# Down projections in halves behind W3, one exclusive or per digit, counted groups without a closing matmul, three counts per word

**Trace summary.** The page is one execution under the profiler, slowest core; times in us unless marked ns, Lnnn a source line. Parts: engine busy times, 40 slices in busy tenths (PEclk is TensorE's granted clock), DMA queues, the critical chain, the costliest instruction groups (busy, mean ns, idle before and its releaser), DMA issues.

```text
span 843.3 us, 14814 instructions
## 1 busy us (share of the span) xinstructions
PE 709.8 (84%) x2859; PEld 406.8 (48%) x2859; DVE 433.1 (51%) x1285; ACT 349.3 (41%) x724; POOL 480.5 (57%) x518
## 2 busy tenths in 40 slices
PE   4989975677779879789887998897998998998993
PEld 2667661233334334344443564464465465465672
DVE  6567875667676776767415025115215215215366
ACT  1433438957675746465133322321331332231710
POOL 4000005757777777677776657777777775777100
PEclk9989997999999999999999999999999999999998
DMA  8211123323333333333552323333333332336404
GB/s 254 78 50 51 58 80 88 107 74 103 107 105 104 101 106 104 94 104 106 182 156 77 86 70 103 103 94 107 103 97 94 104 100 78 101 101 88 39 1 152
DMA packets 47768, 82.45 MB, mean 98 GB/s; under 512 B 14287, under 2 KB 31712, under 8 KB 47712
## 3 DMA queue, kind: packets, MB, share of 16 engines
q0 software_dynamic: 23040, 62.95, 27.7%
q1 hardware_dynamic: 22272, 15.15, 5.9%
q10 hardware_dynamic: 2400, 3.67, 1.3%
HBM read 71.72 MB, written 9.75 MB: 97 GB/s over the span
## 4 chain that ended last, share of the span: by engine, by line
PE 53%; DVE 15%; issue 12%; POOL 7%; DVEq 7%; ACT 2%; DMA 2%; SPq 0%; POOLq 0%; ACTq 0%
PE BIG L841 16%; PE AG L947 8%; POOL ring L598 7%; PE SM L892 7%; PE BIG L985 6%; DVE oh_key L1326 5%; PE BIG L802 4%; PE SM L1016 3%; PE AG L813 2%; DVEq L1326 2%; PE SM L813 2%; PE BIG L783 2%; DVE onehot L1354 2%; DVE X L1434 1%; DMA ring<-message_table,rows 1%
## 5 line engine op out<-in xcount | busy, mean ns | idle before, releaser
L598 POOL DMA_INDIRECT ring<-message_table,rows x480 | 470.9, 981 | 302.0 <-issue 263.1
L1326 DVE TENSOR_SCALAR oh_key<-iota,lists 128x400 f16 x572 | 160.6, 341 | 67.0 <-issue 33.2
L985 PE MATMUL BIG<-oh_key,oh_row 128*128 x572 | 125.3, 345 | 49.2 <-DVE oh_key L1326 16.0
L947 PE MATMUL AG<-ring,onehot 128*128 x564 | 143.2, 386 | 24.1 <-DVE onehot L1354 6.7
L682 ACT ACTIVATE oh_row<-iota,lists 128x128 f32 x320 | 102.2, 389 | 35.5 <-issue 19.5
L947 PEld LDWEIGHTS AG<-ring,onehot 128*128 x564 | 64.1, 114 | 95.8 <-issue 69.4
L985 PEld LDWEIGHTS BIG<-oh_key,oh_row 128*128 x572 | 56.0, 98 | 111.5 <-issue 93.9
L1354 DVE TENSOR_TENSOR onehot<-dst,iota_b 128x512 f16 x141 | 59.3, 426 | 78.7 <-PE AG L947 52.1
L892 PE MATMUL SM<-half_b,late 128*128 128x256 f32 x400 | 91.7, 381 | 0.9 <-ACT late L753 0.9
L841 PE MATMUL BIG<-fT,half_a 128*128 128x512 f32 (+1 forms) x192 | 85.7, 600 | 3.6 <-ACT fT L748 3.6
L892 PEld LDWEIGHTS SM<-half_b,late 128*128 128x128 f32 x400 | 75.0, 190 | 16.8 <-issue 5.7
(11 more groups left out here) (191 smaller groups left out, 654.3 us busy)
## 6 DMA issues: line engine op xcount, KB each, us to landing
ring<-message_table,rows POOLq DMA_INDIRECT x480
message_table<-late SPq DMA_DIRECT2D x10, 512.0 KB, 3.5
out<-X SPq DMA_DIRECT2D x24, 128.0 KB
X<-in_x SPq DMA_DIRECT2D x5, 512.0 KB, 6.6
half_a<-in_f ACTq DMA_DIRECT2D x1, 1024.0 KB, 7.8
half_b<-in_f ACTq DMA_DIRECT2D x1, 1024.0 KB, 5.7
message_table<-late SPq DMA_DIRECT2D x2, 384.0 KB, 2.9
half_a<-in_w_ih_t ACTq DMA_DIRECT2D x1, 768.0 KB, 5.5
```

The costliest lines, as they stand in the source:

```text
L598: nc.gpsimd.indirect_dma_start(ring[:, to * W:(to + 1) * W], None, table, bass.IndirectOffsetOnAxis(ap=rows4[:, k:k + 1], axis=0)).then_in ...
L947: mm = nc.tensor.matmul(AG[b % 2][:, :], tile_of(hots, j), rows[:, 2 * j * W:2 * (j + 1) * W].bitcast(F16), start=not more and j == 0, sto ...
L985: mm = nc.tensor.matmul(b[:, 0:GC], rows[:, 2 * j * P:2 * (j + 1) * P].bitcast(F16), keys[:, 2 * j * GC:2 * (j + 1) * GC].bitcast(F16), st ...
L1326: last = nc.vector.tensor_scalar(ones_of[:, j, :], iota16[:, :], key4[:, j:j + 1], float(-g * GC), ALU.subtract, ALU.is_equal)
```

**Old kernel.**

| quantity | before |
|---|---|
| median of 3 runs | 845.06 us (839.83 to 848.34) |
| profiled execution | 845.12 us |
| its span | 843.3 us |
| TensorE matmul busy | 709.8 us (84%) |
| GpSimd busy | 480.5 us (57%) |
| VectorE busy | 433.1 us (51%) |
| ScalarE busy | 349.3 us (41%) |
| mean granted TensorE clock | 0.971 |
| the chain that ended last | PE 53%, DVE 15%, issue 12%, POOL 7%, DVEq 7% |

**Reference program.**

```python
S = feat[src]                                     # feat = layernorm(x)
def edge_nn(x, W, b):
    h = relu(x @ W.T + b)
    return relu(h @ W.T + b)
for r in range(2):
    msgs = where((rel == r)[:, None], edge_nn(S, W_rel[r], b_rel[r]), msgs)
agg = segment_sum(msgs, dst, num_segments=3125)
i, f, g, o = split(agg @ W_ih.T + b_ih + b_hh, 4, axis=-1)
hn = sigmoid(o) * tanh(sigmoid(i) * tanh(g))
h = relu(relu(hn @ W1.T + b1) @ W2.T + b2)
x = x + (h @ W3.T + b3)
n = layernorm(x)
weights = n @ wr + br                             # top_k picks the rows
y = (gelu(sel @ w1 + b1) @ w2 + b2) * w_sel       # sel = the picked rows of n
x = x + n + (y at the picked rows, else 0)
```

**Change tried.**

- The closing matmul of each of the 64 count groups is gone. ScalarE, which copies a group out, waits for the count of visits instead; the number is kept in a register.
- The plan words hold three counts of 8 bits each, where they held two, both for count groups and for the visits of blocks. TensorE reads the parts out of a word in the middle of the first visit.
- Hot blocks 0 to 3 had one visit of a quad that belonged to none of their edges; they and block 4 now have one matmul with zeros to open the bank. Ring positions of quads and rows are carried in registers and no longer computed from a counter.
- Down projections are placed as single halves, some of them behind W3; those of the last two super-blocks are in three parts, and the last super-block's results are added per block.
- The residual add is a step of its own ahead of the norm.
- A digit round forms the next candidates from a prepared base by one exclusive or; the digits come out already shifted.
- The order (`AHEAD`, `bundles()`) is new.

```diff
-    PACK = 3 if HG % 3 == 0 else 2
+    PACK = 3
+    TRIO = 3
+    WORDS = -(-HG // PACK)
...
-    AHEAD = (1, 1, 2, 2, 3, 3, 4, 4, 4, 8, 11, 15, 20, 30, 32, 37, 46, 47, 56, 62, 64, 67, 70, 72, 73,
-             74, 74, 74, 75, 76, 78, 78, 78, 80, 80, 82, 82, 82, 83, 83, 86, 86, 87, 87, 87, 88, 90, 90, 91, 91)
+    AHEAD = (0, 0, 0, 0, 0, 0, 0, 1, 2, 5, 9, 17, 20, 31, 33, 35, 48, 48, 57, 67, 69, 72, 73, 73, 76, 76, 76, 77,
+             78, 79, 81, 83, 83, 83, 83, 85, 86, 86, 86, 86, 89, 90, 91, 91, 91, 91, 93, 94, 94, 94)
...
+        def filled(*key):
+            n = at[("big",) + key]
+            return n + 1 - sum(1 for item in big_items[:n] if item[0] == "counts")
+
+        def down_parts(s):
+            cuts = (0, HC // 2, HC) if s < NS - 2 else (0, 3, 6, HC)
+            return [range(a, z) for a, z in zip(cuts, cuts[1:])]
...
-                    if b and 1 <= i <= PIECES:
-                        bundle.append(("dense", (b - 1, i - 1)))
-                    if b and i == PIECES + 2:
+                    if b and 2 <= i < PIECES + 2:
+                        bundle.append(("dense", (b - 1, i - 2)))
+                    if b and i == PIECES + 3:
...
+            def halves(s, *pieces):
+                return [("down", (s, j, h)) for j, h in pieces if s >= 0]
+            fixed += [[(kind, 0)] for kind in ("aggT", "gates", "W1", "W2", "W3")]
             for s in range(NS - 1):
-                fixed.append([("aggT", s)] + downs(s - 1, 0) + [("gates", s)] + downs(s - 1, 1))
-                fixed.append([("W1", s)] + downs(s - 1, 2) + [("W2", s)] + downs(s - 1, 3) + [("W3", s)])
+                if s:
+                    fixed.append([("aggT", s)] + halves(s - 1, (0, 0)) + [("gates", s)] + halves(s - 1, (0, 1), (1, 0)))
+                    fixed.append([("W1", s)] + halves(s - 1, (1, 1)) + [("W2", s), ("W3", s)] +
+                                 halves(s - 1, (2, 0), (2, 1), (3, 0)))
                 if s < NS - 2:
-                    fixed.append([("n2T", s)] + hidden(s, 0, HC // 2))
+                    fixed.append([("n2T", s)] + halves(s - 1, (3, 1)) + hidden(s, 0, HC // 2))
                     fixed.append(hidden(s, HC // 2, HC))
             y, z = NS - 2, NS - 1
-            fixed.append([("n2T", y)])
-            fixed.append([("aggT", z)] + hidden(y, 0, 1) + [("gates", z)] + hidden(y, 1, 3))
-            fixed.append([("W1", z)] + hidden(y, 3, 4) + [("W2", z)] + hidden(y, 4, 5) + [("W3", z)] + hidden(y, 5, HC))
-            fixed.append([("n2T", z)])
-            tail = [[x] for x in downs(y, 0, 1, 2, 3)]
-            fixed.append(tail.pop(0))
-            tail += [hidden(z, 0, HC // 2), hidden(z, HC // 2, HC)] + [[x] for x in downs(z, *range(blocks(z)))]
+            fixed.append([("n2T", y)] + halves(y - 1, (3, 1)))
+            fixed.append([("aggT", z), ("gates", z)] + hidden(y, 0, 2))
+            fixed.append([("W1", z)] + hidden(y, 2, 3) + [("W2", z), ("W3", z)] + hidden(y, 3, 6))
+            fixed.append([("n2T", z)] + hidden(y, 6, 7))
+            tail = [hidden(y, 7, 8)] + [[x] for x in downs(y, *range(blocks(y)))] + [hidden(z, c, c + 1) for c in range(HC)]
             for r in range(ROUNDS):
                 fixed.append([("pick", r)] + tail.pop(0))
-            fixed.append([("ties", 0)] + [x for bundle in tail for x in bundle])
+            tail = [x for bundle in tail for x in bundle]
+            fixed.append(tail[:3] + [("ties", 0)] + tail[3:] + downs(z, *range(blocks(z))))
...
+                    vector_steps.append(("residual", s))
...
-                    if (kind, s) == ("pick", ROUNDS - 4):
-                        vector_steps.append(("add0", NS - 2))
...
-                more = (word >> 8) + (word & (BYTE - 1))
+                parts = [act.snap((word >> (8 * k)) & (BYTE - 1), min_val=0, max_val=BYTE - 1) for k in range(PACK)]
+                for k, m in enumerate(parts):
+                    parts_of[w * PACK + k] = m
+                more = sum(parts[1:], parts[0])
                 with act.If(more > 0):
                     with act.Fori(0, more):
                         make_rows()
...
-                    b = big("counts", s)
+                    b = BIG[at[("big", "counts", s)] % 4]
+                    act.reg_mov(visits_done, act.snap(visits_done, min_val=1, max_val=HG * QP + HG + KR) + parts_of[s] + 1)
+                    act.wait_ge(hot_used[1], visits_done)
+                    act.sem_inc(rows_seen, 1)
...
+                for c in down_parts(s)[h]:
...
-            pe.sem_inc(released, RQ)
+            pe.sem_inc(released, RQ - 1)
...
-            def visit(b, more):
+            def visit(b, more, meanwhile=None):
                 pe.wait_ge(oh_ready, seen)
-                if more or b == 0:
-                    pe.wait_ge(landed, quads_in if more else 1)
-                quad = pe.snap(quads_in, min_val=2, max_val=NB * QP)
-                at_quad = pe.snap(((quad if more else quad - 1) % RQ) * (8 * W), min_val=0, max_val=(RQ - 1) * 8 * W)
+                if more:
+                    pe.wait_ge(landed, quads_in)
+                at_quad = pe.snap(next_quad if more else this_quad, min_val=0, max_val=(RQ - 1) * 8 * W,
+                                  guaranteed_mod_val=0, out_of_modulus=8 * W)
...
+                    if j == 1 and meanwhile:
+                        meanwhile()
...
+                    pe.reg_mov(this_quad, at_quad)
+                    pe.reg_mov(next_quad, (at_quad + 8 * W) % (RQ * 8 * W))
 
             def segment(b, rest):
 
                 if not rest:
-                    blocks_of[b] = pe.value_load(plan[0:1, 7, b:b + 1], min_val=0, max_val=BYTE * BYTE - 1)
+                    if b % TRIO == 0:
+                        blocks_of[b // TRIO] = pe.value_load(plan[0:1, 7, b // TRIO:b // TRIO + 1], min_val=0,
+                                                             max_val=BYTE ** TRIO - 1)
                     if b >= 2:
                         pe.wait_ge(agg_done, b - 1)
-                    visit(b, False)
-                more = blocks_of[b] & (BYTE - 1) if rest else blocks_of[b] >> 8
+
+                    def parts():
+                        m = pe.snap((blocks_of[b // TRIO] >> (8 * (b % TRIO))) & (BYTE - 1), min_val=0, max_val=BYTE - 1)
+                        parts_of[b, True] = pe.snap(m >> 1, min_val=0, max_val=BYTE - 1)
+                        parts_of[b, False] = pe.snap((m + 1) >> 1, min_val=0, max_val=BYTE - 1)
+                    if b > HOT:
+                        visit(b, False, parts)
+                    else:
+                        nc.tensor.matmul(AG[b % 2][:, :], zeros[:, 0:P], zeros[:, 0:1].broadcast_to([P, W]), start=True, stop=False,
+                                         skip_group_check=True)
+                        parts()
+                more = parts_of[b, rest]
...
-                row = pe.snap(rows_in, min_val=2, max_val=HG * QP + 1)
-                at_rows = pe.snap(((row if more else row - 1) % RR) * (8 * P), min_val=0, max_val=(RR - 1) * 8 * P)
+                at_rows = pe.snap(next_row if more else this_row, min_val=0, max_val=(RR - 1) * 8 * P,
...
+                            mm.then_inc(hot_used[0], 1)
+                            meanwhile()
+                    if h or not meanwhile:
+                        mm.then_inc(hot_used[h], 1)
                 pe.reg_add(hot_seen, hot_seen, 1)
                 pe.reg_mov(key_at, (at_keys + 8 * GC) % (KR * 8 * GC))
                 if more:
                     pe.reg_add(rows_in, rows_in, 1)
+                    pe.reg_mov(this_row, at_rows)
+                    pe.reg_mov(next_row, (at_rows + 8 * P) % (RR * 8 * P))
 
             def count(g):
 
                 if g % PACK == 0:
                     groups_of[g // PACK] = pe.value_load(plan[0:1, 1, g // PACK:g // PACK + 1], min_val=0,
                                                          max_val=BYTE ** PACK - 1)
-                more = (groups_of[g // PACK] >> (8 * (g % PACK))) & (BYTE - 1)
+
+                def part():
+                    parts_of[g] = pe.snap((groups_of[g // PACK] >> (8 * (g % PACK))) & (BYTE - 1), min_val=0,
+                                          max_val=BYTE - 1)
                 b = big("counts", g)
-                count_visit(g, b, False)
-                with pe.If(more > 0):
-                    with pe.Fori(0, more):
+                count_visit(g, b, False, part)
+                with pe.If(parts_of[g] > 0):
+                    with pe.Fori(0, parts_of[g]):
                         count_visit(g, b, True)
-                nc.tensor.matmul(b[:, 0:2], zeros[:, 0:P], zeros[:, 0:2], start=False, stop=True,
-                                 skip_group_check=True).then_inc(big_full, 1)
...
+                def packed(row, n, out):
+                    words = -(-n // 3)
+                    second, third = -(-(n - 1) // 3), -(-(n - 2) // 3)
+                    w = pn[:, 0, 0:words]
```

(119 more changed lines are left out.)

31 lines of the change are left out of this document (13 added, 18 removed).

**Estimate beforehand.** The prediction saw no engine full while counting, the gather queue being nearest to a limit (181 of 190 us). It took 17 us off counting and 4 off the tail: 845 - 17 - 4 = 824 us, range 808 to 839.

**After the run.** Slower: a run takes 1.6% more time than it did.

The change made the kernel slower: 857.89 us (856.09 to 858.96, 10 runs) against 843.6 us (839.83 to 848.34, 10 runs). The ratio is 1.0163, 95% interval 1.0139 to 1.0187, so about 14 us. The forecast was 824 us, range 808 to 839.

A forecast was written before the change was run, and what follows sets the result against it.

The forecast's parts named there:

- The new order frees gather slots earlier: Counting, 140 to 330 us: block 4 opens after two count groups, not four; with issue worth 9 us.
- The gather queue allows 17 us and not much more: Counting, 140 to 330 us: 145 gathers at about 1.25 us need 181 of 190 us, forbidding much more than 17 us.
- 17 us in the counting stage from closing matmuls (5), empty visits (3), and issue and earlier slots (9): 140 to 330 us: 64 closing matmuls, four empty visits, plan-word arithmetic and loads, and slot waits shrink, partly hidden: 17 us.
- The tail, 4 us net: F1 chunks moved behind last W3 save 2 us, seven digit rounds about 2.5; most comes back behind the ties; 4 net.
- The rival: VectorE delays block closings and stalls gathers some 20 us beyond the gains: 856 us; slower by over 1% had chance 0.05.

**Why the prediction was wrong.**

The forecast was 824 us, faster with a chance of 0.84; measured were 857.9 us, 14 us slower than the 843.6 us of before.

**The main cause.** In the new order table, the visits of block 9's second part and of block 10 stand behind the last dense product of the counting. The ring of eight gathered quads stays full, and GpSimd waits 20.8 us between 402 and 423 us. With these three entries alone put back the changed kernel took 848.9 us, and with the whole old table, the rest of the change kept, 844.1 us (ratio to before 0.9994, 0.9972 to 1.0017). So the table is the whole loss, and three of its entries are 9 of the 14 us; how the other 5 divide among the rest of the entries wasn't separated. It costs through the gather queue: TensorE waits 21.9 us for gathers with the new table and 11.3 us with the old one. With only three of four gathers per quad the new table is 1.5 us slower than the old one in place of 13.8, though the ring is then full for up to 25.8 us at a time. How large the cost is depends on the rest of the kernel: in the kernel before, the same three entries moved alone made a wait of 18.4 us and cost 3.1 us.

**The new order frees gather slots earlier.** This is the step that gave the forecast the wrong sign. I looked at the first entries of the table (block 4 opens after two count groups, not four) and did not follow the later ones, where the order goes the other way. The early part did what was said: the wait of 6.74 us ahead of 180 us is gone. But the queue then waited 8.40 us ahead of 293 us (1.04 us before), 4.21 us ahead of 352 us (3.07 us before) and 20.79 us ahead of 423 us. By 402 us both kernels had issued the same 204 gathers.

**The gather queue allows 17 us and not much more.** I used the queue as a bound for the counting stage only, where 181 of 190 us were its minimum. The kernel's 480 gathers at 1.25 us are 600 us, and they took 650 us from 133 to 783 us. So from the first gather to the last there were 50 us of slack at most, and what TensorE saves there can end the gathers earlier only as fewer waits of the queue.

**17 us in the counting stage from closing matmuls (5), empty visits (3), and issue and earlier slots (9).** This term of the sum failed too: it was about 0. With the old table the stretch from first to last count matmul took 280.3 us against 279.7 us, and the queue did not swallow a gain there: with three of four gathers per quad it is 280.0 us against 279.2 us. Putting a zero matmul of two columns back into each of the 64 groups cost 0.45 us. The profile's 0.17 us for each was a duration, not a time in which TensorE kept something else from running: where a dense matmul follows at once, its row starts 0.02 to 0.04 us after theirs. The prediction also took two thirds of the loads of plan words out; that holds for the blocks (25 to 9), but the count groups keep two thirds of theirs (32 to 22). Nor did issue shrink in the chain (22.7% to 23.3%). No engine is full there: from 140 to 400 us of before TensorE is busy for 206.6 of 260 us, GpSimd for 190.0, VectorE for 179.9 and ScalarE for 168.2. That the hand-over between them sets the pace fits these numbers, but no run took it apart.

**The tail, 4 us net.** This size held in the run with the old table, and the same in after: from the gate stage of the last super-block to the end it is 59.2 us against 62.9 us, 3.7 us. In after it is 1.8 us less up to the first digit round (2 forecast) and 3.7 us less in the rounds, whose starts are 2.12 us apart where it was 2.79 us; 1.8 us come back behind the ties, where TensorE's last down projections end the chain.

**A gain that the sum did not have.** I put nothing down for the down projections in halves. With three of four gathers per quad the change (old table) is 11.6 us faster than the kernel before treated alike (831.0 against 842.6 us), and the time between the gate stages of the second and the sixth super-block shrinks most. That the halves do it, by filling TensorE's waits for the norm and for W2, is my reading; no run put them back alone. With all gathers this and the tail's gain vanish, 844.1 against 844.4 us: the queue swallows part (it costs the change 13 us and the kernel before 3 us), and about 4 us are given back between the first W3 and its norm, where the residual add now stands ahead of the one-hots by the trace (not run by itself).

**The rival** was near the truth in part. I named the balance of TensorE and GpSimd that the order table keeps, with VectorE's late closings of blocks as the trigger, and 856 us as the price, with a chance of 0.05 for any slower outcome. The table was the cause, but not through VectorE: TensorE was at work on the dense product. The price fell within 2 us of the measured time by luck: a stall of 20 us beyond the 21 us of gains would make 865 us, and one of 20 us in all 844 us.

**What to carry to other kernels.**

When a queue runs for most of the kernel, write down its minimum (here 480 times 1.25 us) and its waits first; while it has little slack, a saving elsewhere can be swallowed by it. In a static order, ask for each long piece of work how long the ring goes without a release, against how long the ring lasts (eight slots of four gathers are about 40 us when empty; here no visit began between 387.4 and 422.3 us, and the ring was full by 402.7 us). A table tuned for one set of durations has to be read entry by entry. Neither the queue's longest wait nor the sum of its waits gave the price by itself in these runs; lightening the queue and measuring again told what the table cost through it.

**What the runs showed that was not expected.**

- This kernel had two limits that were equal to within some 3 us. A quarter fewer gathers moved the kernel before by 0.5% only, and the change with the old table alone moved it by nothing; both together gave 1.6%.
- Waits came with a lower clock. Behind the 3.10 us wait at 404 us of after, four count matmuls took 1.51 us in place of 0.85, and the dense product 12.86 us against 10.96 us before. The granted clock was 0.66 in 404 to 414 us of after and 1.00 before in the same stretch (after first, then before):

```profile
404.00:414.00 10.00, 6.22 (x18) 2.44 (x17) 1.91 (x5) 2.89 (x7) 0.00 (x0) 0.66 0.48 186
```

```profile
404.00:414.00 10.00, 7.43 (x34) 3.25 (x31) 7.27 (x21) 2.12 (x4) 7.56 (x9) 1.00 0.64 223
```

(The columns are the stretch, its length, busy us of TensorE, its weight loads, VectorE, ScalarE and GpSimd, then the clock, the DMA share and GB/s.) A mean of 0.66 lies between the two levels of 1.2 and 2.4 GHz, so part of the stretch ran at the lower one; TensorE had just been idle for 3.10 us. From 409.6 us it worked without a gap, and the granted clock was 1.00 again in 414 to 423 us. The Trainium skill, "TensorE: Matmul & The Clock Gate", Part 1, says that the throttled state is the default and that activity releases it; the trace agrees.
